# Another order of TensorE's work in the two-group attention scan

## What was changed

Other orders on three engines.

On TensorE a pair now begins with group b's turn; then come a's gather, two of the four rounds of b's attention, a's W_ih, the x part of a's logits, the third round, the h part of the logits, the fourth round, and then the six products of `WcxT` ahead of the six of `WhhT`. VectorE places b's weights before it makes `comb`, and makes the low half of h last in the pair, after b's division. ScalarE signals the float16 half of h before it writes the third tanh; a new semaphore, `hidden_read`, keeps `WhhT` from overwriting what the third tanh reads.

```diff
 VectorE, pair
-                if end:
-                    dve.wait_ge(S(f"gathered{a}"), ta_)
-                    tsc(comb[a][:], psC[a], COL["b_comb"], 0.0, ALU.add, ALU.max).then_inc(S(f"comb_ready{a}"), 1)
                 if b is not None:
                     dve.wait_ge(S(f"turned{b}"), tb_ + 1)
...
+                if end:
+                    dve.wait_ge(S(f"gathered{a}"), ta_)
+                    tsc(comb[a][:], psC[a], COL["b_comb"], 0.0, ALU.add, ALU.max).then_inc(S(f"comb_ready{a}"), 1)
                 if begin:
...
-                if begin and end:
-                    dve.wait_ge(S(f"h_kept{a}"), ta_)
-                    tt(h16[a][:, 1], h[a][:], h16[a][:, 0], ALU.subtract).then_inc(S(f"h_split{a}"), 1)
                 if b is not None:
                     dve.wait_ge(S(f"attended{b}"), tb_ + 1)
                     own(dve.reciprocal(rsum[b][:], psU[b][:, C:C + 1]))
                     tsc(applied[b], psU[b][:, 0:C], rsum[b][:], None, ALU.mult).then_inc(S(f"applied{b}"), 1)
+                if begin and end:
+                    dve.wait_ge(S(f"h_kept{a}"), ta_)
+                    tt(h16[a][:, 1], h[a][:], h16[a][:, 0], ALU.subtract).then_inc(S(f"h_split{a}"), 1)
 ScalarE, pair
-                    act.activation(h16[a][:, 0], psH[a], ACT.Tanh, bias=b_h[:])
-                    act.activation(to, psH[a], ACT.Tanh, bias=b_h[:]).then_inc(S(f"h_kept{a}"), 1)
+                    act.activation(h16[a][:, 0], psH[a], ACT.Tanh, bias=b_h[:]).then_inc(S(f"h_kept{a}"), 1)
+                    act.activation(to, psH[a], ACT.Tanh, bias=b_h[:]).then_inc(S(f"hidden_read{a}"), 1)
 TensorE, pair
+                if b is not None:
+                    pe.wait_ge(S(f"exp_ready{b}"), tb_ + 1)
+                    mm(psT[b], ...).then_inc(S(f"turned{b}"), 1)
                 if end:
                     pe.wait_ge(S(f"applied{a}"), ta_)
                     mm(psC[a], applied[a], pick[:], ...).then_inc(S(f"gathered{a}"), 1)
                 if b is not None:
-                    pe.wait_ge(S(f"exp_ready{b}"), tb_ + 1)
-                    mm(psT[b], ...).then_inc(S(f"turned{b}"), 1)
-                if begin:
-                    mm(psL[a], ident[:, a * BG:(a + 1) * BG], one(XL, ta_), start=True, stop=False)
+                    attention(b, tb_, range(0, 2))
                 if end:
                     pe.wait_ge(S(f"comb_ready{a}"), ta_)
                     mm(psH[a], W["WihT"], comb[a][:], ...).then_inc(S(f"hidden_ready{a}"), 1)
+                if begin:
+                    mm(psL[a], ident[:, a * BG:(a + 1) * BG], one(XL, ta_), start=True, stop=False)
                 if b is not None:
-                    attention(b, tb_, range(0, 2))
+                    attention(b, tb_, range(2, 3))
                 if begin:
                     pe.wait_ge(S(f"h_ready{a}"), ta_ + 1)
                     mm(psL[a], h[a][:], wat[:, 1, :], ...).then_inc(S(f"logits_ready{a}"), 1)
                 if b is not None:
-                    attention(b, tb_, range(2, 4))
+                    attention(b, tb_, range(3, 4))
                 if begin:
+                    (six products of WcxT into psC[a])
                     if end:
+                        pe.wait_ge(S(f"hidden_read{a}"), ta_)
                         pe.wait_ge(S(f"h_split{a}"), ta_)
                         (six products of WhhT into psH[a])
...
-                    (six products of WcxT into psC[a])
```

More of the change, by code:

```diff
@@ L1396, in pair @@
             def pair(a, ta_, b, tb_, end, begin):
+                if b is not None:
+                    pe.wait_ge(S(f"exp_ready{b}"), tb_ + 1)
+                    mm(psT[b], expd[b][:].rearrange("b a l -> b (a l)"), ident[0:BG, 0:BG],
+                       start=True, stop=True).then_inc(S(f"turned{b}"), 1)
                 if end:
@@ L1401, in pair @@
                 if b is not None:
-                    pe.wait_ge(S(f"exp_ready{b}"), tb_ + 1)
-                    mm(psT[b], expd[b][:].rearrange("b a l -> b (a l)"), ident[0:BG, 0:BG],
-                       start=True, stop=True).then_inc(S(f"turned{b}"), 1)
-                if begin:
-                    mm(psL[a], ident[:, a * BG:(a + 1) * BG], one(XL, ta_), start=True, stop=False)
+                    attention(b, tb_, range(0, 2))
                 if end:
@@ L1416, in pair @@
                 if b is not None:
-                    attention(b, tb_, range(2, 4))
+                    attention(b, tb_, range(3, 4))
                 if begin:
+                    for i in range(3):
+                        for k in range(2):
+                            x_t = xh16[:, ds(ta_, 1), a * BG:(a + 1) * BG, k:k + 1].rearrange("p t b k -> p (t b k)")
+                            mm(psC[a], WP["WcxT"][:, i], x_t, start=(i + k == 0), stop=False, skip_group_check=True)
                     if end:
+                        pe.wait_ge(S(f"hidden_read{a}"), ta_)
                         pe.wait_ge(S(f"h_split{a}"), ta_)
@@ L1426, in pair @@
                         mm(psH[a], W["WhhT"], h[a][:], start=True, stop=False, skip_group_check=True)
[L1427 to L1430, removed]
             scan(pe, pair)
```

## The program it belongs to

```
def step(carry, x):
    h, stopped = carry
    ...
    logits = concat([x, h]) @ W_attn.T + b_attn
    aw = softmax(logits)
    applied = aw @ enc
    comb = relu(concat([x, applied]) @ W_comb.T + b_comb)
    h_new = tanh(comb @ W_ih.T + b_ih + h @ W_hh.T + b_hh)
    out = h_new @ W_out.T + b_out
    ...
```

## The kernel as it stood

| what | value |
|---|---|
| median of three runs | 1421.04 us |
| profiled execution, its own time | 1422.9 us |
| its span | 1421.1 us |
| one pair near 450 us, from the logits' weight load (450.05 us) to the next one (453.18 us) | 3.13 us |
| 400 to 500 us: busy PE, DVE, ACT, POOL | 93.20, 40.77, 33.13, 0.00 us |
| granted TensorE clock, 400 to 500 us | 1.00 |

### Its profile

The page is one execution under the profiler, slowest core; times in us unless marked ns, Lnnn a source line. Parts: engine busy times, 40 slices in busy tenths (PEclk is TensorE's granted clock), DMA queues, the critical chain, the costliest instruction groups (busy, mean ns, idle before and its releaser), DMA issues. The chain is left out here.

```text
span 1421.1 us, 35476 instructions
## 1 busy us (share of the span) xinstructions
PE 1056.6 (74%) x11032; PEld 828.7 (58%) x11032; DVE 784.6 (55%) x2928; ACT 595.3 (42%) x1536; POOL 475.7 (33%) x964
## 2 busy tenths in 40 slices
PE   2369999999999963675766537536544699999997
PEld 2356777777777753424445325325334588888886
DVE  7453444444444366758647667667675455555554
ACT  1712333333333342535767567558554322222221
POOL 4047777761000022003953663663566100000000
PEclk9566999999999976588766665666655699999999
DMA  3000000000000011021000000000000000000001
GB/s 155 1 1 0 0 0 0 0 0 0 0 0 0 0 45 59 1 81 68 1 0 1 1 0 1 1 0 2 1 0 1 1 1 0 0 0 0 0 0 59
DMA packets 2434, 17.08 MB, mean 12 GB/s; under 512 B 848, under 2 KB 976, under 8 KB 1360
## 3 DMA queue, kind: packets, MB, share of 16 engines
q1 hardware_dynamic: 2384, 16.52, 3.0%
HBM read 14.42 MB, written 2.10 MB: 12 GB/s over the span
## 5 line engine op out<-in xcount | busy, mean ns | idle before, releaser
L1035 PE MATMUL bank<-zT_high_,weights_halves 128*128 x512 | 165.0, 403 | 11.0 <-ACTq L266 11.0
L338 ACT ACTIVATE ring<-R,nm,rs 128x128 f32<-128x128 f32 (+1 forms) x320 | 131.5, 482 | 96.2 <-POOL nm L325 80.8
L827 ACT ACTIVATE ring<-bank 128x512 f32<-128x512 f32 x128 | 76.7, 599 | 220.2 <-PE bank L1035 220.2
L1391 PE MATMUL bank<-W1B 128*8 128x129 f32 x4096 | 160.3, 284 | 0.0
L322 POOL TENSOR_SCALAR nm<-mv 128x4 f32<-128x4 f32 x104 | 32.7, 314 | 348.0 <-DVE mv L315 342.0
L347 PE MATMUL bank<-ident,ring 128*128 128x128 f32 x288 | 67.7, 380 | 103.5 <-ACT ring L338 90.9
L1341 ACT ACTIVATE h<-bank,b_h 128x32 f32<-128x32 f32 x128 | 36.9, 288 | 247.9 <-PE bank L1409 247.9
L662 DVE TENSOR_TENSOR ring<-ring,bank 128x512 f32<-128x512 f32 x128 | 88.0, 688 | 71.2 <-ACT ring L827 34.4
L347 PEld LDWEIGHTS bank<-ident,ring 128*128 128x128 f32 x288 | 48.2, 198 | 135.2 <-issue 89.2
L1028 PEld LDWEIGHTS bank<-W1B,ring 128*128 128x128 f32 x1024 | 122.9, 192 | 4.3
L1028 PE MATMUL bank<-W1B,ring 128*128 128x128 f32 x1024 | 123.3, 275 | 0.0
(11 more groups left out here) (265 smaller groups left out, 2303.5 us busy)
## 6 DMA issues: line engine op xcount, KB each, us to landing
X<-x_dram SPq DMA_DIRECT2D x1, 2048.0 KB, 7.7
R<-ctxT_dram SPq DMA_DIRECT2D x1, 2048.0 KB, 12.1
R<-ctx_tok_dram SPq DMA_DIRECT2D x1, 2048.0 KB, 7.7
R<-condb_dram SPq DMA_DIRECT2D x1, 2048.0 KB, 7.5
W1B<-wgu_dram SPq DMA_DIRECT2D x1, 2048.0 KB, 13.0
out_dram<-X SPq DMA_DIRECT2D x1, 2048.0 KB, 6.3
W1B<-wgf_dram SPq DMA_DIRECT2D x1, 1024.0 KB, 4.7
W1B<-wdn_dram SPq DMA_DIRECT2D x1, 1024.0 KB, 15.0
```

The lines of the kernel that those rows point to most:

```text
L338: last = act.activation(dst[:, q * C:(q + 1) * C], one(src, j), ACT.Identity, bias=nm[w][u][:, q:q + 1], scale=rs[w][u][:, q:q + 1])
L827: act.activation(ring[f][e % 2][:], bank[f][:], ACT.Silu).then_inc(S("ffn_silu"), 1)
L1035: last = mm(ps, wgu2[w_][:, e, at:at + P], zT2[z_][:, ds(n * 512, 512)], start=(i == 0), stop=(i == 2))
L1391: last = mm(psU[g][32 * j:32 * j + 8, :], aw[g][:, j, 8 * q:8 * (q + 1)], EW1[:, g * (BG // 2) + 4 * j + q, :], start=(q == 0), stop=(q == 3))
```

## On the chip

Change in run time: +18.7%.

The changed kernel takes 1691.49 us, the median of four runs (1681.0 to 1695.15), against 1420.76 us before: a ratio of 1.187, with a 95% interval of 1.178 to 1.196. The profiled execution has a span of 1693.4 us, so 272.3 us were added to the 1421.1 us of before.

What follows compares the result with a forecast made beforehand. The prediction took a closed ring of in-order waits in 126 looped scan pairs as the bound: about 0.7 us added, 0.35 us saved, so 0.35 us a pair, 44 us, giving 1465 us, 8 times in 10 between 1440 and 1495 us.

Steps and rivals of the forecast that it cites:

- the ring of waits: In the scan's 126 looped pairs: gather, comb, W_ih, tanh, logits, attention's end, division, next gather; low half, W_hh, turn join.
- the idle time moves in front of W_hh: TensorE in each scan pair: W_cx waits out only part of the division, so the idle time falls before W_hh.
- The length of a pair: Each looped scan pair: about 0.7 us added, 0.35 us saved, so 0.35 us longer; 44 us over 126 pairs.
- The 0.2 us saved by one attention round less behind the logits: Logits to division: one attention round instead of two, eight fewer loads, saving about 0.2 us a pair.
- The 0.15 us which W_ih was to gain: Comb to W_ih on TensorE: no queue behind the turn and x logits, gaining about 0.15 us a pair.
- W_hh to the turn: TensorE before the next gather: the six W_hh products become a link of 0.15 to 0.22 us.
- some clock: TensorE's smaller busy share in the scan might cost some clock; no size given, only a longer upper side.
- The way to the other side: Early division keeps the low half off the ring and TensorE full; gather's 35.8 us wait vanishes: about 1387 us.

## Looking back

### Why the prediction was right in direction and wrong in size

The main cause: on VectorE the low half of the hidden state is made after the division instead of before it. With this line alone moved in the kernel before, the time was 1711.2 us; with it alone moved back in the changed kernel, 1441.8 us; the whole change took 1691.5 us against 1420.8 us, where 1465 us had been forecast, between 1440 and 1495 us. The late low half lengthens the ring of waits, and the idle time that it opens in front of W_hh costs TensorE its full clock; the clock is the larger part, 187 us.

- **Which waits would form the ring: right.** The prediction said that the low half, W_hh and the turn (the product that turns b's weights) become links between the division and the next gather, and that the idle time moves in front of W_hh. The trace shows it: W_hh's products waited 77.0 us in 122 pairs for the low half, and the gather's wait of 35.8 us was gone.
- **The length of a pair: half the size.** It forecast 0.35 us more a pair, 44 us in all. At full clock a pair took 3.68 and 3.95 us in turn, against 3.13 us: 0.69 us more, 87 us. The 0.2 us saved by one attention round less behind the logits came: from the load of the h logits to the division it took 0.60 us (414.05 to 414.65), before 0.83 us (450.05 to 450.88). Two terms were off. The 0.15 us which W_ih was to gain, by no longer queueing behind the turn and the x part of the logits, did not come: it loaded 0.20 us after the end of `comb` before (452.19 to 452.39) and 0.21 us after it now (413.05 to 413.26), with TensorE's loads waiting for `comb` alone; so these 0.2 us are what W_ih takes to start after `comb`, and had been taken for a queue. And the restart of TensorE's loop, 0.27 us in every second pair, had not shown before, where the engine waited at that place for the division; behind W_hh it is a link of the ring, 0.14 us a pair in the mean, and it had no term in the sum. W_hh to the turn took 0.26 us instead of the 0.15 to 0.22 us assumed.
- **The clock: the step that failed.** The prediction let the idle time cost "some clock" as a longer upper side, and had no sum for it. It was the largest term: with eight extra products in the idle time of each pair, whose result nobody reads, the same order took 1504.2 us, 187 us less, with the granted clock at 0.93 to 1.00 between 110 and 480 us instead of 0.50 to 0.53. The 85 us that stayed over before are, nearly, the longer ring. The price stood in the trace of before, where the scan ran at half the clock up to 131 us: a gather every 4.85 us (121.34 to 126.19) against 3.13 us later, 1.72 us a pair or 217 us in 126 pairs. That belonged beside the sum as a case with a chance of its own. The two gathers:

```profile
121.34 0.50 PEld L1399 LDWEIGHTS bank<-pick,W1B 128*128 128x128 f32 x2 [0.37 <-DVE W1B L1296]
...
126.19 0.50 PEld L1399 LDWEIGHTS bank<-pick,W1B 128*128 128x128 f32 x2 [0.37 <-DVE W1B L1296]
```

- **What went before the fall.** Before, TensorE was busy for 4.74 of each 5 us in the slow beginning, got the full clock at 131 us and kept it. After, it was busy about 8.6 of each 10 us; the clock came back five times, for about 3 to 7 us (the longest from 97 to 104 us and from 411 to 418 us), and fell again, after stretches such as 415 to 416 us with 0.36 us of work. The longest wait in front of W_hh was 0.9 to 1.0 us. The Trainium skill, in "TensorE: Matmul & The Clock Gate", section "A second HAM failure mode: psum-queue depth-cycling", tells of a kernel in which short, frequent idle spells between groups of products made the clock swing between its two levels; the trace agrees, with 0.50 and 1.00 within one scan.
- **The way to the other side** was that the division ends so early that the low half is no link, TensorE stays full and the 35.8 us in which the gather waited are saved (1387 us). It would have needed the low half off the ring. With it moved back before the division, W_hh waited only 7.8 us, in 23 pairs, yet the kernel took 1441.8 us. The restart of the loop is now a link in every second pair, and the pairs of 3.06 and 3.32 us near 450 us are on average no shorter than those of before (3.13 us). Of the 22 us over before, about 13 us, by an estimate from the lengths of the pairs, lie in two stretches in which the clock fell again.

### What to carry to other kernels

When an instruction moves down one engine's list, follow its consumer in the list of the engine that it feeds: everything behind the consumer there waits too, and an in-order list can close a ring that the diff doesn't show. Where TensorE is nearly full and runs at the full clock, price each new idle spell twice: once as a wait, and once as the whole stage at half the clock, with the length of a pair, or of whatever repeats there, read from a place of the trace where the clock is low. To tell the two apart on the chip, fill the idle time with products that nothing reads.

### What the runs showed of the hardware that was not expected

- Idle spells of at most about 1 us in each pair were enough to hold the granted clock at 0.50 for nearly all of a scan of 680 us, with TensorE shown busy 86% of the time (86.20 of 100 us); work without a use, in the same place, gave 187 us back.
- The busy share in the profile hardly tells the two cases apart: products at half the clock look busier. The changed kernel has a share of 75%, the one before 74%.
- The restart of TensorE's loop costs 0.27 us where nothing hides it (16.3 us, 60 times).
- Up to about 329 us, where GpSimd still computes flags, making the low half took VectorE up to about 0.5 us instead of 0.17 us in some pairs (0.50 us at 299.83 us in the kernel before); later it never did. Both falls of the clock in the run with the low half moved back lie in this time. That GpSimd is the cause was not tested.
